# Causal attention stage of an eight-layer residual stack: the result norm, the gathers and one root in other places

## The edit

- `return_stage` is gone. The gathers and adds of batch 0 are steps of the stream, in front of everything else of it.
- The gathers of batches 2 and 3 stand in two groups of four (two tiles each) at other places, the adds too.
- For batch 1 `lstat` and `lroot` stand 25 units earlier.
- The norm of the attention's result is on DVE, in eight pieces between the maxima: two `pcentre` (subtract the mean, times the gain), four `proot` (a first guess, then three Newton steps), two `pgain` (times the root, plus `n`). `papply` on ACT and `proot` and `pgain` on POOL are gone.
- `pshift` goes from place 80 to 93, `pscatter` from 130 to 135.2.

```diff
-def return_stage(nc, m, b, results):
...
+    USUAL_RETURN = (-110.8, -110.6, -99.5, -99.3), (-102.5, -100.5, -93.5, -91.5)
+    RETURNS = {0: ((-95, -94, -93, -91), (-93.5, -92.5, -90.5, -89.5)),
...
+        early = 25 if j == 1 else 0
...
-        order.put(at - 79.9, "lroot", j)
+        order.put(at - early - 79.9, "lroot", j)
...
-        order.put(at + 130, "pscatter", j)
+        order.put(at + 135.2, "pscatter", j)
...
+                elif kind == "pcentre":
+                    for t in (2 * n, 2 * n + 1):
+                        ins = v.scalar_tensor_tensor(m.ys[:, j, t, :], m.ys[:, j, t, :], k["pmv"][:, t, 0:1], m.ln1_g[:],
+                                                     ALU.subtract, ALU.mult)
+                    ins.then_inc(k["pcentred"], 1)
+                elif kind == "proot":
+                    half, rs, scr = k["phalf"][:], k["prs"][:], k["pscr"][:]
+                    if n == 0:
+                        link(v.tensor_scalar(half, k["pmv"][:, :, 1], EPS, None, ALU.add))
...
+                    else:
+                        link(v.tensor_tensor(scr, rs, rs, ALU.mult))
+                        link(v.tensor_tensor(scr, scr, half, ALU.mult))
+                        link(v.scalar_tensor_tensor(rs, scr, 1.5, rs, ALU.add, ALU.mult))
+                elif kind == "pgain":
+                    dve.wait_ge(k["pshifted"], j + 1)
+                    dve.wait_ge(k["pcentred"], upto("pcentre", j, n))
+                    for t in (2 * n, 2 * n + 1):
+                        ins = v.scalar_tensor_tensor(m.ys[:, j, t, :], m.ys[:, j, t, :], k["prs"][:, t:t + 1],
+                                                     k["n"][:, j % RN, t, :], ALU.mult, ALU.add)
+                    ins.then_inc(k["pnormed"], 1)
...
-        return_stage(nc, m, 0, results1)
```

More of the change, by code:

```diff
@@ L1961, in causal_phase @@
         at = UNITS * j
[L1962 to L1971, removed]
+        gathers, restores = RETURNS.get(j, USUAL_RETURN)
+        for t in range(NT):
+            for c in range(2):
+                order.put(at + gathers[t] + 0.1 * c, "return", j, 2 * t + c)
+            order.put(at + restores[t], "restore", j, t)
+        early = 25 if j == 1 else 0
         for h in range(2):
-            order.put(at - 81 + h, "lstat", j, h)
+            order.put(at - early - 81 + h, "lstat", j, h)
             order.put(at - 71 + 1.5 * h, "lapply", j, h)
-        order.put(at - 79.9, "lroot", j)
+        order.put(at - early - 79.9, "lroot", j)
         for c in range(DC):
@@ L2008, in causal_phase @@
             order.put(at + LAG + 7 + 4 * v + 0.2, "value", j, v)
-        order.put(at + 80, "pshift", j)
+        order.put(at + 93, "pshift", j)
         for h in range(2):
             order.put(at + 93.6 + 1.5 * h, "pstat", j, h)
-            order.put(at + 103.5 + 1.5 * h, "papply", j, h)
-            order.put(at + 103.6 + 1.5 * h, "pgain", j, h)
-        order.put(at + 95.2, "proot", j)
+            order.put(at + 96.4 + 1.5 * h, "pcentre", j, h)
+            order.put(at + 105.4 + 1.5 * h, "pgain", j, h)
+        for part in range(4):
+            order.put(at + 99.4 + 1.5 * part, "proot", j, part)
         order.put(at + 110, "pcopy", j)
@@ L2041, in causal_phase @@
             ("sums", [P, NT], F32), ("ex", [P, NT, NW], F32), ("al", [P, NT, NW + 1], F32), ("alt", [NW + 1, S], F32),
-            ("shift", [P, NT], F32), ("lshift", [P, NT], F32), ("lrs", [P, NT], F32), ("pshift", [P, NT], F32),
+            ("shift", [P, NT], F32), ("lshift", [P, NT], F32), ("lrs", [P, NT], F32), ("phalf", [P, NT], F32),
+            ("pscr", [P, NT], F32), ("pguess", [P, NT], I32),
             ("prs", [P, NT], F32), ("pst", [P, NT, 6], F32), ("pmv", [P, NT, 2], F32), ("var", [P, NT], F32),
@@ L2298, in _ @@
                     identity(k["n"][:, j % RN], m.xs[:, j], n, k["shift"], k["rs"], k["applied"])
-                elif kind == "papply":
-                    act.wait_ge(k["prooted"], j + 1)
-                    identity(m.ys[:, j], m.ys[:, j], n, k["pshift"], k["prs"], k["papplied"])
                 elif kind == "turn_n":
@@ L2383, in moments_of @@
                         ins = v.bn_aggr(mv[:, t, :], st[:, t, :])
-                    ins.then_inc(done, 1)
+                    if done is None:
+                        link(ins)
+                    else:
+                        ins.then_inc(done, 1)
             v.tensor_copy(k["later"][:], m.later[:]).then_inc(k["masked"], 1)
@@ L2390, in _ @@
                 if kind == "restore":
-                    dve.wait_ge(here[n], 32 * j)
+                    dve.wait_ge(here[n], 32 * (j + 1))
                     add_results(nc, m, link, k["got"], j, n)
@@ L2451, in _ @@
                     dve.wait_ge(k["divided"], upto("select", j, NG - 1))
-                    if j:
-                        dve.wait_ge(k["prooted"], j)
-                    moments_of(m.ys[:, j], n, k["pst"], k["pmv"], k["pstated"])
+                    moments_of(m.ys[:, j], n, k["pst"], k["pmv"], None)
+                elif kind == "pcentre":
[7 more added lines that the diff above has]
+                        link(v.tensor_scalar(half, k["pmv"][:, :, 1], EPS, None, ALU.add))
+                        link(v.tensor_scalar(k["pguess"][:], half.bitcast(I32), 1, None, ALU.arith_shift_right))
+                        link(v.tensor_scalar(rs.bitcast(I32), k["pguess"][:], -1.0, float(0x5F3759DF), ALU.mult, ALU.add))
+                        link(v.tensor_scalar(half, half, -0.5, None, ALU.mult))
+                    else:
+                        link(v.tensor_tensor(scr, rs, rs, ALU.mult))
[8 more added lines that the diff above has]
+                    ins.then_inc(k["pnormed"], 1)
                 elif kind == "pchoose":
@@ L2541, in _ @@
                     root(k["rs"][:], k["shift"][:], k["mv"], k["rooted"])
[L2542 to L2552, removed]
                 elif kind == "return":
-                    u = (j - 1) * NT + n // 2
+                    u = j * NT + n // 2
                     if n % 2 == 0 and u >= 2:
```

4 lines of the change are left out of this document (2 added, 2 removed).

## The computation

```python
# fourth layer: two experts of 16 per row; the stage gathers their rows and adds them
routed = routed + combine[:, e:e + 1] * y
# fifth layer (on the normed x)
cat = jnp.concatenate([context, decoder_h_t], axis=2)
x = x + jnp.tanh(cat @ W_c.T)
# sixth layer, with x now the normed x
wei = jnp.einsum('bhtf,bhsf->bhts', q, k) * d ** (-0.5)
wei = jax.nn.softmax(jnp.where(mask, wei, -jnp.inf), axis=-1)      # causal, 16 heads
attn = jnp.einsum('bhts,bhsf->bhtf', wei, v).transpose(0, 2, 1, 3).reshape(b, t, d)
y = x + layernorm(attn, ln1_g, ln1_b)
topv, topi = jax.lax.top_k(y.reshape(-1, d) @ gate_W, K)          # two experts of eight
```

## The kernel as it stood

| | |
|---|---|
| time, median of 3 runs | 2180.38 us (2177.42 to 2181.18) |
| the profiled execution's own time, and its span | 2191.36 us, 2189.7 us |
| mean granted clock of PE | 0.862 |
| busy share of the span, PE / DVE / ACT / POOL | 74% / 41% / 34% / 32% |
| return stage, first gather to last add | 865.68 to 878.25 us |
| causal stage, first to last instruction | 879.21 to 1335.3 us |
| PE busy of 486 us from 862 to 1348 us | 307.61 us |

### Its profile

One profiled execution on the slowest core, in us unless ns is written; L12 is line 12 of the kernel. 1 busy time (PEld: TensorE's weight loads), 2 busy tenths in 40 slices (PEclk: granted clock), 3 DMA queues, 4 the chain that ended last, 5 costly groups with the idle time before them and its releaser, 6 DMA issues. The chain is left out here.

```text
span 2189.7 us, 25883 instructions
## 1 busy us (share of the span) xinstructions
PE 1618.2 (74%) x8296; PEld 993.5 (45%) x8296; DVE 904.5 (41%) x2416; ACT 740.8 (34%) x1314; POOL 709.3 (32%) x1238
## 2 busy tenths in 40 slices
PE   5898989899996686457777861999999422336993
PEld 3333323333334374233444431888888312324772
DVE  3466666666564643224554641011101455530011
ACT  2365665566563042114445550222222000001110
POOL 3533454443202453335154443222120122204202
PEclk8899999999997798568998995999999655557997
DMA  5633132323205244053251300656655000105432
GB/s 163 91 50 53 31 45 45 50 40 46 45 1 159 13 131 110 24 59 56 33 76 16 55 11 29 213 182 200 195 177 172 25 29 29 30 10 159 137 121 84
DMA packets 155045, 174.78 MB, mean 80 GB/s; under 512 B 30632, under 2 KB 138717, under 8 KB 154913
## 3 DMA queue, kind: packets, MB, share of 16 engines
q1 hardware_dynamic: 138113, 145.13, 28.1%
q0 software_dynamic: 14208, 25.53, 4.9%
q10 hardware_dynamic: 2592, 2.49, 0.4%
HBM read 111.00 MB, written 23.36 MB: 61 GB/s over the span
## 5 line engine op out<-in xcount | busy, mean ns | idle before, releaser
L1830 DVE TENSOR_REDUCE ctxat_mx<-banks 128x1 f32<-128x512 f32 x512 | 333.8, 686 | 190.8 <-PE banks L1608 190.1
L1778 ACT ACTIVATE ctxat_probs<-banks 128x1024 f32<-128x1024 f32 x256 | 261.0, 1024 | 172.4 <-PE banks L1629 167.5
L1079 ACT ACTIVATE mx_hidden<-banks,mx_b 128x256 f32<-128x256 f32 (+1 forms) x248 | 121.0, 488 | 447.9 <-PE banks L1054 447.9
L1066 PE MATMUL banks<-mx_w,mx_hidden 128*128 128x256 f32 (+1 forms) x1120 | 251.2, 382 | 4.0 <-ACT mx_hidden L1079 1.2
L1054 PE MATMUL banks<-mx_xt,mx_w 128*128 128x256 f32 (+1 forms) x992 | 239.3, 400 | 9.2 <-DMA mx_b<-in_m_b 9.2
L1066 PEld LDWEIGHTS banks<-mx_w,mx_hidden 128*128 128x128 f32 (+1 forms) x1120 | 202.8, 184 | 46.1 <-ACT mx_hidden L1079 10.1
L1054 PEld LDWEIGHTS banks<-mx_xt,mx_w 128*128 128x128 f32 x992 | 191.3, 194 | 52.4 <-issue 14.5
L1608 PE MATMUL banks<-ctxat_ks,ctxat_qs 99*128 99x512 bf16 x512 | 189.2, 388 | 30.2 <-DVE ctxat_mx L1830 25.7
L2431 DVE TENSOR_REDUCE causal_mx<-banks 128x1 f32<-128x128 f32 (+3 forms) x256 | 119.5, 488 | 150.7 <-PE banks L2193 148.0
L987 POOL DMA_INDIRECT mx_xg<-tokens,mx_ids x70 | 68.7, 982 | 273.1 <-PE banks L1040 226.1
L1629 PE MATMUL banks<-ctxat_qs,ctxat_ks 101*128 101x512 bf16 x512 | 153.7, 382 | 0.6 <-ACT ctxat_probs L1778 0.5
(11 more groups left out here) (517 smaller groups left out, 2670.8 us busy)
## 6 DMA issues: line engine op xcount, KB each, us to landing
mx_w<-in_m_w SPq DMA_DIRECT2D x62, 1024.0 KB, 5.2
ctxat_ks<-ctxat_kp SPq DMA_DIRECT2D x96, 128.0 KB
ctxat_qs<-ctxat_qp SPq DMA_DIRECT2D x96, 128.0 KB, 4.5
results<-mx_res SPq DMA_DIRECT2D x62, 128.0 KB, 1.7
causal_ks<-causal_kp SPq DMA_DIRECT2D x48, 128.0 KB, 4.5
causal_qs<-causal_qp SPq DMA_DIRECT2D x48, 128.0 KB, 5.4
results<-expert_res SPq DMA_DIRECT2D x46, 128.0 KB, 2.1
mx_b<-in_m_b SPq DMA_DIRECT2D x31, 128.0 KB, 7.1
```

What stands on the lines that cost most here:

```text
L1066: ins = nc.tensor.matmul(m.ps[0:tiles[t], 6 + u % 2, 0:D], k["hidden"][:, i % 2, f, starts[t]:starts[t] + tiles[t]], k["w2"][:, i % 2, f, ...
L1079: nc.scalar.activation(k["hidden"][:, i % 2, f, :], m.ps[:, 2 + n % 4, 0:rows], ACT.Relu, bias=k["b1"][:, i % 2, f:f + 1]).then_inc(k["rel ...
L1778: nc.scalar.activation(k["probs"][:, u % 4, :, :], m.ps[:, at:at + 2, :], ACT.Exp)\
L1830: v.tensor_reduce(k["mx"][:, g % 2, n // HG % NT, n % HG:n % HG + 1], m.ps[:, u % 2, :], AX_X, ALU.max)\
```

## A guess before measuring

No engine was full; PE waited for DVE's maxima, DVE for gathers behind POOL's splits, and the first scores for batch 1's norm. Terms summed to −28.4 from 2191.36: 2163.0 us profiled, 2152 us median, range 2134 to 2170.

## Measured

Run time went down by 1.6%.

The changed kernel takes 2145.09 us (median of 4 runs, 2140.46 to 2146.51), the kernel before 2180.57 us (4 runs); the ratio is 0.9836 with a 95% interval of 0.9819 to 0.9854. It is 35.5 us faster; 28.4 were forecast. The profiled executions are 45.5 us apart, 2191.36 and 2145.86 us. Of these, 36.0 lie in the part that was changed, from the last copy of the experts' rows (DVE, 862.11 us before, 860.74 now) to the last scatter (1334.35 and 1296.99 us). The other 9.5 lie in code that is the same in both, and the execution profiled before was itself 10.8 us above the median.

What follows compares the result with a forecast made beforehand.

Steps and rivals of the forecast that it cites:

- Batch 0's return inside the stream (+1.7): Head of the stream: moving batch 0's gathers and adds in costs 1.7 us, bounds +0.7 to +4.
- The early root (−13.0): Before the stream's first scores: batch 1's root ahead of the splits saves 13.0 us, until query rows land at 944.44.
- The rival that nothing would be gained: Stream's start: first scores wait for something else, so neither 13.0 nor 2.5 comes; 2167 us, chance 0.07.
- The clock behind it (−2.5): Stream's first 21 us: a shorter PE pause raises the granted clock from 0.62, saving 2.5 us (0 to 6.7).
- Gathers of batch 2 (−8.7): Batch 2's gathers ahead of splits: the 8.69 us DVE-maxima wait and 2.5 of clock go, 2.5 given back.
- I give back 2.5: Behind batch 2's gathers: the next batch's norm becomes late, its `lapply` waiting for the last split; costs 2.5 us.
- The norm's pieces (+11.5): In the stream: norm instructions on DVE cost 7, 3 and 1.5 us in batches 0, 1 and 2; bounds 0 to 26.
- the rival that goes slower: Batches 0 and 1: DVE held 1.05 us at each of 42 instructions beside POOL's splits; 2191 us, chance 0.04.
- The rival in which the pieces are free: In the stream: all 11.5 us of norm work on DVE hide and the clock gives 4 more; 2136 us, chance 0.11.
- The later `pscatter` (0, and the 9.27 us stay): Behind batch 0's scatters: POOL's order is unchanged, so nothing is gained and the 9.27 us transferred-maxima wait stays.
- The rival that named this gain: Batch 0's scatters: the later place puts the transfers ahead of them and 9.27 us go; 2143 us, chance 0.02.
- The collision: Rival: the late maxima transfer behind scatters moves from batch 0 to batch 1, adding 9.3 us; 2161 us, chance 0.12.

## Afterwards

### Why the prediction came out as it did

- **Batch 0's return inside the stream (+1.7):** right, 1.0 to 1.3, and by its own terms: the first gather starts 7.5 us behind the experts' end where it started 3.6 behind it (3.9 more, for 4.43 counted), and gathers and adds take 13.2 us (868.26 to 881.42) where 12.57 and 0.7 were counted.
- **The early root (−13.0):** right, and its next limit too: −12.5 in the trace, 12.9 and 12.6 by undoing it and doing it alone. The rival that nothing would be gained is out.
- **The clock behind it (−2.5):** this step failed. The granted clock of the stream's first 21 us is 0.62 in both kernels, and u0 to u16 gained 0.3. The low level, 0.50, lasted 15.6 us into the stream behind a pause of 16.92 us and 15.7 us into it behind one of 2.64. That the length of the pause had set the clock was a guess, and the rows refute it; what keeps the clock low there stays open.
- **Gathers of batch 2 (−8.7):** the direction was right, the size was not: −3.9, or 3.7 by undoing it. The step that was mis-sized is "I give back 2.5". The place was named, the root behind the query split and ACT's norm behind the root, but not what stands behind ACT's norm: exponents that PE needs. That cost 4.5 us, and moving the root removed 6.4. The −2.5 of clock counted there didn't come either; with the root moved, 1.7 us of it came (u48 to u64 takes 17.38 us at a granted clock of 1.00, where the kernel before took 19.05 at 0.91). And u16 to u32 became 1.8 us longer, at a granted clock of 0.55 where the two profiles of the kernel before show 0.67 and 0.60.
- **Gathers of batch 3 (−12.6):** near, 12.0 by undoing it, and 9.5 to 14.9 by what stands beside the adds.
- **The norm's pieces (+11.5):** mis-sized, +4.4 in the stream by putting the norm back. Few pieces are held, and most of their time doesn't reach PE, which fits its two units of slack: the 21 pieces of batch 0 last 8.75 us and cost 3.8 where +7 was forecast, and of 3 and 1.5 in the next two batches came 0.6 and nothing that can be told. By the Trainium skill, "SBUF — State Buffer", section "Who interferes with whom", a VectorE instruction with two SBUF inputs contends with a GpSimd instruction that reads SBUF: the trace agrees, 1.00 us beside POOL's subtraction against 0.16 alone. What the sum overrated is how often the two meet. So the rival that goes slower, which needed 0.90 us a piece in batches 0 and 1, is far off: the 42 pieces there last 17.25 us, 0.41 each. The rival in which the pieces are free is out too.
- **The last batch (−4.8):** right, −5.7.
- **The later `pscatter` (0, and the 9.27 us stay):** `pscatter` indeed stands behind the same root as before, and the transfer is still issued 2.56 us behind the first scatter. For `pshift` the step was wrong: before, that of batch 0 stood ahead of batch 2's root in front of the sixth layer, and now it stands behind that root and the eight gathers that follow it; no run moved it by itself. The larger miss is that the wait fell to 2.7 us, 6.6 in the stretch. The step "places change and order doesn't: 0" looked at POOL's list alone; the length of the wait isn't set by the place of the scatters in it. What sets it stays open; the early fetch is only seen with it. The rival that named this gain named the wrong reason, a transfer ahead of the scatters. The collision didn't move to batch 1 either: its transfer still goes 0.28 us ahead of the first scatter (1197.10 and 1197.38).

The misses have both signs. The clock and batch 2's gathers promised 7.0 us that didn't come. The norm of batches 1 and 2 cost 3.2 us less than forecast, that of batch 0 with batch 3's gathers 3.9 less, and 6.6 us came behind the scatters where none was forecast. The total came out 7.6 us better in the trace than the sum; that it is no further off is in part luck, as the misses offset each other.

### What to carry to other kernels

When a step is moved ahead of a queue, look for every other step of its kind that is still in that queue: the change cured one root of three, and the other two were worth some 5 us more, nearly all of it at one of them. A give-back isn't priced by the wait that is late next, but by what is queued behind the waiting instruction on its engine. Small operations between steps that have slack can cost far less than their durations in the middle of a stream, depending on what stands beside them, and cost all of it at the end, so the same code can be right for the last batch and wrong for the others.

### What the hardware showed unexpectedly

- A transfer of 8 KB issued 2.56 us behind the first of eight indirect scatters kept PE waiting until 6.9 to 8.1 us after its issue in ten profiles, and until 13.5 to 14.1 us in three. Both profiles of a kernel fell on the same side, and kernels whose lists agree at that place differed. The longer one went with a fetch of instructions that starts ahead of the transfer's packets.
- Holding the scatters back until the transfer had landed took 4.8 us out of batch 0's stretch, and PE then waited 7.4 us for a transfer behind batch 1's scatters.
- A pause of PE cut from 16.92 to 2.64 us left the granted clock of the 21 us behind it at 0.62: the first 15.6 or 15.7 us of them at 0.50, the rest at 1.00 and 0.99.
